# A block of linear attention, causal softmax attention and experts: masked row maxima by VectorE, with a new order of the attention

## The diff under test

- Maxima: no mask products. `mask_bf` becomes 128 x 512, and VectorE reads each length of each head with a `tensor_tensor_reduce` that adds the mask and takes the maximum.
- Shift: the maxima are negated and split as columns (`shift_parts`), then turned by one matmul (`turn_shifts`, rounds marked e in the order), copied by ScalarE and sent by one DMA instead of two.
- Rotation: `hc` and `hs` are formed from the turned, normalised tile in PSUM; the constant shift of h enters by products with `wqk_shift` and `wswap_shift` ahead of it.
- Parts: the second part comes from PSUM on VectorE, the third on GpSimd. The steps of the second gate move behind the unit (2, 2) of the maxima.
- Inverse roots: logarithm and exponential on ScalarE instead of a power on GpSimd, at all five norms.
- Order: ten units of maxima before the first scores; y puts filler matmuls ahead of a unit of maxima.
- Loads: `x` comes laid out by partition; the key bias and three of the modulation blocks have transfers of their own.

```diff
...
-PATTERN = "ffffffffssfzsfzssfzfzssfzsfzssfzfzwfwfwfsssfsfwssfsfsfsssfwfsfsfsssffssswsfswswssscwssswwswswwww"
...
+PATTERN = "ffyfyfyefyyfyyfyyfyyefyyfyyssfzsssfzsfzsfzesssfzwfssfsswefsswsfwsefsssfwssfssfswesfwsswescsswssswsswswsswwww"
...
-                    for s in range(SHIFTS):
-                        if s == 0:
-                            sp.wait_ge(neg_first, e + 1)
-                        else:
-                            sp.wait_ge(m_free, PLACE[("end", e)] + 1)
-                        sp.dma_start(q_st[TERMS + s:TERMS + s + 1, h:h + heads].rearrange("o h (t n) -> o (h t) n", t=T),
-                                     neg[e][0:heads * T, s]).then_inc(shift_in[e], 16)
+                    if e == 0:
+                        sp.wait_ge(first_rows, 1)
+                    else:
+                        sp.wait_ge(round_read, ROUND[("e", e, 0)] + 1)
+                    sp.dma_start(q_st[TERMS:ROWS, h:h + heads].rearrange("s h (t n) -> s (h t) n", t=T),
+                                 neg[e][0:SHIFTS * heads * T]).then_inc(shift_in[e], 16)
...
-                    nc.gpsimd.tensor_tensor(rstd[k][:, tile], ve[k][:, tile], half[:, tile], ALU.pow).then_inc(ln_rstd[k], 1)
...
+                def third_part(i):
+                    (_, n), k = halves(i // 2), i % 2
+                    pool.wait_ge(part_ready[1][k], i // 2 + 1)
+                    pool.wait_ge(rest_ready[k], i // 2 + 1 if k == 0 else 2)
+                    nc.gpsimd.tensor_tensor(parts[k][:, 2, n], rest[k][:, n], parts[k][:, 1, n], ALU.subtract).then_inc(part_ready[2][k], 1)
...
+                def inverse_root(k, lo, hi, n):
+                    act.wait_ge(ln_mean_var[k], hi)
+                    nc.scalar.activation(log_var[k][:, lo:hi], mv[k][:, lo:hi, 1], ACT.Ln, bias=eps[:]).then_inc(ln_log[k], 1)
+                    act.wait_ge(ln_log[k], n)
+                    nc.scalar.activation(rstd[k][:, lo:hi], log_var[k][:, lo:hi], ACT.Exp, scale=-0.5).then_inc(ln_rstd[k], 1)
...
+                nc.scalar.activation(wqk_shift[:], wqkvTs[:, 0:2], ACT.Copy, scale=colmod[:, SBM:SBM + 1]).then_inc(shift_weights, 1)
+                nc.scalar.activation(wswap_shift[:], wswapTs, ACT.Copy, scale=colmod[:, SBM:SBM + 1]).then_inc(shift_weights, 1)
...
-                def second_part(i):
-                    (_, n), k = halves(i // 2), i % 2
-                    act.wait_ge(rest_ready[k], i // 2 + 1)
-                    nc.scalar.activation(parts[k][:, 1, n], rest[k][:, n], ACT.Copy).then_inc(part_ready[1][k], 1)
...
+                def shift_rows(e, src):
+                    n = SHIFTS * ENDS[e][1] * T
+                    return nc.scalar.activation(neg[e][0:n], src[0:n, 0:P], ACT.Copy)
...
+                for (kind, g, k), n in ROUND.items():
+                    act.wait_ge(round_ps, n + 1)
+                    if kind == "e":
+                        shift_rows(g, bank[n % 3]).then_inc(round_read, 1)
+                    else:
+                        exponential(g, k, bank[n % 3]).then_inc(round_read, 1)
...
+                pe.wait_ge(shift_weights, 2)
+                for k in range(2):
+                    if k == 1:
+                        pe.wait_ge(x1_ready, T)
+                    for h in range(2):
+                        _, n = halves(h)
+                        mm(qk_bank[k][h][:, 0:HALF], wqk_shift[:, k], cosT[:, n], stop=False)
+                        mm(qk_bank[k][h][:, 0:HALF], wswap_shift[:, k], sinT[:, n], start=False, stop=False)
...
+                    keep_clock(zeros, slot[:, 0])
+                    if u not in ADDED:
+                        lo = MAX_UNITS[u][0][0] * P
                         for i in range(2):
-                            mm(slot[:, i, lo + qt * P:lo + (qt + 1) * P], ident_bf[:], mask_bf[:], start=(n == 0), stop=False, skip_group_check=True)
-                    for qt, lo in MAX_UNITS[u]:
+                            for n in range(len(MAX_UNITS[u])):
+                                mm(slot[:, i, lo + n * P:lo + (n + 1) * P], ident_bf[:], mask_bf[:, N - P:N], start=(n == 0), stop=False, skip_group_check=True)
+                    for first, (qt, lo) in enumerate(MAX_UNITS[u]):
                         n = (qt + 1) * P
                         for i in range(2):
                             row = slice((h + i) % J * 32, ((h + i) % J + 1) * 32)
-                            last = mm(slot[:, i, lo:lo + n], q_rows[row, g, qt * P:n], k_rows[row, g, 0:n], start=False, skip_group_check=True)
+                            last = mm(slot[:, i, lo:lo + n], q_rows[row, g, qt * P:n], k_rows[row, g, 0:n],
+                                      start=(u in ADDED and first == 0), skip_group_check=True)
...
-                def turn_maxima(e):
-                    at = PLACE[("end", e)]
-                    h, heads = ENDS[e]
-                    pe.wait_ge(m_free, max(PLACE[((h + heads) // 2 - 1, UNITS - 1)] + 1, at - MAX_SLOTS + 1))
-                    nc.tensor.transpose(max_slot[at % MAX_SLOTS][0:heads * T, 0, 0:P], mx[:, h:h + heads].rearrange("p h t -> p (h t)"),
-                                        ident).then_inc(m_ps, 1)
...
+                def turn_shifts(e):
+                    n = SHIFTS * ENDS[e][1] * T
+                    pe.wait_ge(turn_step, 2 * e + 2)
+                    if e == 0:
+                        pe.wait_ge(v_ready, 2)
+                        dst, done = pv_bank, first_turned
+                    else:
+                        dst, done = round_slot(ROUND[("e", e, 0)]), round_ps
+                    mm(dst[0:n, 0:P], turn[e][:, 0:n], ident_bf[:]).then_inc(done, 1)
...
-                def rotate(h):
-                    _, n = halves(h)
-                    dve.wait_ge((h2T_by_dve, h2T_by_act)[h], 1)
-                    nc.vector.tensor_tensor(hc[:, n], h2T[:, n], cosT[:, n], ALU.mult).then_inc(hc_ready, 1)
-                    nc.vector.tensor_tensor(hs[:, n], h2T[:, n], sinT[:, n], ALU.mult).then_inc(hs_ready, 1)
-                dve.wait_ge(colmod_ready, 2)
-                dve.wait_ge(xn2T_ps, 1)
-                nc.vector.tensor_scalar(h2T[:, 0:HALF], xn2T_bank[0][:, 0:HALF], colmod[:, CB:CB + 1], colmod[:, SBM:SBM + 1],
-                                        ALU.mult, ALU.add).then_inc(h2T_by_dve, 1)
-                dve.wait_ge(late_in, 16)
-                rotate(0)
...
+                def second_of(i):
+                    (_, n), k = halves(i // 2), i % 2
+                    dve.wait_ge(part_ready[0][k], i // 2 + 1)
+                    nc.vector.scalar_tensor_tensor(parts[k][:, 1, n], qk_bank[k][i // 2][:, 0:HALF], col(QB + k), parts[k][:, 0, n],
+                                                   ALU.add, ALU.subtract).then_inc(part_ready[1][k], 1)
...
+                def rotate(h):
+                    _, n = halves(h)
+                    dve.wait_ge(xn2T_ps, h + 1)
+                    for dst, turn, ready in ((hc, cosT, hc_ready), (hs, sinT, hs_ready)):
+                        nc.vector.scalar_tensor_tensor(dst[:, n], xn2T_bank[h][:, 0:HALF], colmod[:, CB:CB + 1], turn[:, n],
+                                                       ALU.mult, ALU.mult).then_inc(ready, 1)
+                dve.wait_ge(colmod_ready, 2)
+                dve.wait_ge(late_in, 16)
+                rotate(0)
+                rotate(1)
+                nc.vector.tensor_scalar(h2T[:, HALF:N], xn2T_bank[1][:, 0:HALF], colmod[:, CB:CB + 1], colmod[:, SBM:SBM + 1],
+                                        ALU.mult, ALU.add).then_inc(h2T_by_dve, 1)
...
                     for qt, lo in MAX_UNITS[u]:
-                        last = nc.vector.tensor_reduce(mx[:, h:h + 2, qt], slot[:, :, lo:lo + (qt + 1) * P], AX_X, ALU.max)
+                        n = (qt + 1) * P
+                        if u in ADDED:
+                            for i in range(2):
+                                last = nc.vector.tensor_tensor_reduce(sums[at % 2][:, i * N + lo:i * N + lo + n], slot[:, i, lo:lo + n], mask_bf[:, N - n:N], 1.0, NEG,
+                                                                      ALU.add, ALU.max, mx[:, h + i, qt:qt + 1])
+                        else:
+                            last = nc.vector.tensor_reduce(mx[:, h:h + 2, qt], slot[:, :, lo:lo + n], AX_X, ALU.max)
                     last.then_inc(m_free, 1)
-                def shift_parts(e):
-                    at, n = PLACE[("end", e)], ENDS[e][1] * T
-                    src = max_slot[at % MAX_SLOTS][0:n, 0, 0:P]
-                    dve.wait_ge(m_ps, at + 1)
-                    nc.vector.tensor_scalar(neg[e][0:n, 0], src, -1.0, None, ALU.mult).then_inc(neg_first, 1)
-                    dve.wait_ge(neg_first, e + 1)
-                    nc.vector.scalar_tensor_tensor(neg[e][0:n, 1], src, -1.0, neg[e][0:n, 0], ALU.mult, ALU.subtract).then_inc(m_free, 1)
+                def shift_parts(e, at):
+                    h, heads = ENDS[e]
+                    n = heads * T
```

(72 more changed lines are left out.)

229 lines of the change are left out of this document (122 added, 107 removed).

## The computation

```python
# x: (8, 512, 128) f32; c: (8, 128); 16 heads of 8 channels
mod = silu(c) @ wmod                       # six rows: sa, ca, ga, sb, cb, gb
h = layernorm(x) * (1 + ca) + sa
x = x + ga * linear_attention(h)           # products of per-head states, layernorm, Wo
h = layernorm(x) * (1 + cb) + sb
# the second block, of h:
q_in = rope(h, sin, cos)                   # pairs of channels are rotated
q = q_in @ Wq.T + bq; k = q_in @ Wk.T + bk; v = h @ Wv.T + bv
scores = einsum('bhqd,bhkd->bhqk', q, k) * 8 ** -0.5
scores = where(causal, scores, -inf)
ctx = softmax(scores) @ v
x1 = layernorm(h + ctx @ Wout.T + bout, w1, b1)
# softmax gates over 8 experts, the two largest kept, weighted sum of expert outputs
x = x + gb * layernorm(x1 + moe(x1), w2, b2)
```

## Baseline

| what | value |
|---|---|
| time, median of 2 runs (lowest, highest) | 106.65 us (106.14 to 107.15) |
| the profiled execution: its time / span of its slowest core | 105.07 us / 103.3 us |
| spans of the 8 cores | 99.5 to 103.3 us |
| busy: PE, DVE, ACT, POOL | 86.8, 74.2, 39.5, 49.6 us |
| chain that ended last, by engine | PE 36%, DVE 27%, DMA 17% |

### One profiled run, no edit

The page is one execution under the profiler, slowest core; times in us unless marked ns, Lnnn a source line. Parts: engine busy times, 40 slices in busy tenths (PEclk is TensorE's granted clock), DMA queues, the critical chain, the costliest instruction groups (busy, mean ns, idle before and its releaser), DMA issues.

```text
span 103.3 us, 1638 instructions; the slowest of 8 cores (99.5 to 103.3 us)
## 1 busy us (share of the span) xinstructions
PE 86.8 (84%) x552; PEld 44.5 (43%) x552; DVE 74.2 (72%) x196; ACT 39.5 (38%) x86; POOL 49.6 (48%) x97
## 2 busy tenths in 40 slices
PE   5969997898585699579999999898999897999930
PEld 1339884643461354134433353432233525534920
DVE  4874266698999688939797898975202785799991
ACT  5203313001167128454640785776880002083400
POOL 7989964546569200024240355344751059407450
PEclk9999999999999999999999999999999999999997
DMA  2999930000000725562610610150000000000011
GB/s 46 245 254 277 292 147 0 0 3 0 6 0 11 217 80 132 111 155 75 189 35 3 198 32 10 21 189 1 1 0 6 0 0 0 3 0 0 0 45 56
DMA packets 4390, 7.34 MB, mean 71 GB/s; under 512 B 1115, under 2 KB 3035, under 8 KB 4382
## 3 DMA queue, kind: packets, MB, share of 16 engines
q1 hardware_dynamic: 4238, 7.04, 24.5%
q10 hardware_dynamic: 144, 0.20, 1.0%
HBM read 6.15 MB, written 1.05 MB: 70 GB/s over the span
## 4 chain that ended last, share of the span: by engine, by line
PE 36%; DVE 27%; DMA 17%; issue 5%; SPq 5%; POOL 4%; ACT 3%; POOLq 1%; DVEq 0%
PE psum L553 35%; DMA q_st<-neg 10%; POOL rstd L367 4%; DMA xs<-in_x 4%; DMA qD<-parts 3%; DVE zs L1184 3%; DVE stats L857 3%; SPq L339 2%; DVE mix L1170 2%; DVE hs L1010 2%; ACT probs L535 2%; SPq L326 1%; DVE mv L862 1%; DVE rest L1033 1%; DVE mx L1057 1%
## 5 line engine op out<-in xcount | busy, mean ns | idle before, releaser
L1057 DVE TENSOR_REDUCE mx<-psum 128x2 f32<-128x1024 f32 (+3 forms) x32 | 25.1, 821 | 5.1 <-PE psum L553 4.5
L443 POOL TENSOR_SCALAR_AFFINE_SELECT probs<-probs 128x256 f32<-128x256 f32 (+1 forms) x40 | 14.7, 367 | 29.1 <-ACT probs L535 27.9
L535 ACT ACTIVATE probs<-psum 128x512 f32<-128x512 f32 x40 | 21.3, 599 | 13.7 <-PE psum L553 13.6
L553 PE MATMUL psum<-still 128*128 128x512 bf16 x51 | 16.2, 439 | 1.3 <-DVE still L851 1.3
L553 PE MATMUL psum<-q_st,k_st 128*128 128x384 bf16 (+2 forms) x64 | 13.3, 302 | 3.5 <-DMA q_st<-neg 2.7
L367 POOL TENSOR_TENSOR rstd<-ve,half 128x2 f32<-128x2 f32 (+1 forms) x12 | 8.0, 673 | 11.2 <-DVE ve L867 11.1
L553 PE MATMUL psum<-probs,vaug 128*18 128x512 f32 (+3 forms) x128 | 11.0, 437 | 0.0
L553 PEld LDWEIGHTS psum<-q_st,k_st 128*128 128x128 bf16 x64 | 4.9, 97 | 11.3 <-DMA q_st<-neg 4.0
L553 PEld LDWEIGHTS psum<-still 128*128 128x128 bf16 x51 | 5.3, 110 | 8.1 <-issue 3.9
L553 PE MATMUL psum<-k_rows,q_rows 32*128 32x512 bf16 (+3 forms) x64 | 8.5, 302 | 0.0
L553 PE MATMUL psum<-mask_bf,ident_bf 128*128 128x128 bf16 x64 | 7.6, 220 | 1.1 <-DVE k_rows L1048 0.9
(11 more groups left out here) (163 smaller groups left out, 145.8 us busy)
## 6 DMA issues: line engine op xcount, KB each, us to landing
q_st<-qD SPq DMA_DIRECT2D x4, 288.0 KB
k_st<-kD SPq DMA_DIRECT2D x12, 96.0 KB
late_sb<-in_late SPq DMA_DIRECT2D x1, 896.0 KB, 10.7
vectors_sb<-in_vectors SPq DMA_DIRECT2D x1, 516.0 KB, 7.9
experts_sb<-in_experts SPq DMA_DIRECT2D x1, 516.0 KB, 4.9
early_sb<-in_early SPq DMA_DIRECT2D x1, 512.0 KB, 6.2
pick<-in_picks SPq DMA_DIRECT2D x1, 512.0 KB, 10.2
kD<-parts SPq DMA_DIRECT2D x3, 128.0 KB
```

Source lines behind the costliest of these rows:

```text
L443: nc.gpsimd.affine_select(diag, diag, pattern=pattern, compare_op=ALU.is_ge, fill=0.0, base=0, channel_multiplier=-1).then_inc(masked, 1)
L535: nc.scalar.activation(probs[g % 2][k][:], bank[n % 3], ACT.Exp, scale=SCALE).then_inc(exp_probs, 1)
L553: return nc.tensor.matmul(dst, lhsT, rhs, start=start, stop=stop, **flags)
L1057: last = nc.vector.tensor_reduce(mx[:, h:h + 2, qt], slot[:, :, lo:lo + (qt + 1) * P], AX_X, ALU.max)
```

## A guess before measuring

One dependent chain bounds the time up to the attention; from about 36 us VectorE's row maxima and TensorE share the limit. Terms -5 + 4.3 - 1.5 - 1 = -3.2 us gave 103.5 us, 80% range 100.5 to 108.5.

## Measured

Faster: a run takes 5.9% less time than it did.

The kernel takes 99.71 us (median of 11 runs, 98.27 to 101.47) against 106.43 us before (10 runs): a ratio of 0.9405, 95% interval 0.9326 to 0.9485, or 6.3 us. That is faster than the range of the prediction, and twice the gain that it gave. All ratios here are of undisturbed (fast) runs alone, each against runs of the kernel before made beside it, so they differ a little from the quotient of the medians.

A forecast was written before the change was run, and what follows sets the result against it.

The forecast's parts named there:

- the price of the masked maxima: Attention, VectorE: 64 add-and-maximum operations at 336 to 759 ns, some 33.5 us against 25.1 us, +8.4 us.
- the overlap: Masked maxima on VectorE: overlap of neighbouring operations brings 35.0 us for 16 heads to some 33.5 us.
- the risk of this price on the slow side: Attention: each of 64 add-and-maximum operations costs 100 ns more and VectorE alone bounds it: +6.4 us, about 110 us.
- The stretch of the maxima: Attention, first to last row maxima: 33.7 + 8.4 - 4 = some 38 us.
- 4 us returned from TensorE's queue and the waits: Stretch of the maxima: dropping 64 mask products and narrowing the split of the shifts returns about 4 us.
- The 5.1 us that the prediction called waits for TensorE: Stretch of the maxima before the change: 5.1 us of VectorE's 33.7 us were taken as waits for TensorE.
- The start of the maxima, 5 us earlier: Ahead of the attention: rotation, second part and roots let the maxima start about 5 us earlier, near 31 us.
- the roots: Ahead of the maxima: four GpSimd roots of 0.7 us, two in this row, become short ScalarE pairs.
- The early rotation: Ahead of the maxima: the rotation no longer waits for h2T, part of the 5 us earlier start.
- The lighter queue behind the maxima, 1.5 us: Rest of the attention after the last maxima, 9.8 us before: less queued ahead of it, -1.5 us.
- the tail, 1 us: Kernel's tail, behind the attention: the changed inverse roots give another 1 us.

## Looking back

### Why the prediction was wrong in size

The direction was right (faster), the size was not: 103.5 us was forecast, with 100.5 to 108.5 us as the range, and 99.71 us was measured (ratio 0.9405, 0.9326 to 0.9485).

The measured gain has no single cause. VectorE's last result comes 6.9 us earlier: about 4.0 us of that lie ahead of the maxima, 1.3 us in their stretch, 1.9 us behind it. Two causes are shown by runs. The larger is TensorE's relief from the mask products in the maxima's stretch, bought at a quarter of the forecast price: with the mask products put back on TensorE alone the kernel took 100.37 us (ratio 0.9573, 1.8 us lost), and the stretch 33.94 us instead of 32.20. The other, ahead of the maxima, is above all that GpSimd's work was moved out of VectorE's way: with GpSimd's product and sum, the second gate and the row of h put back between the rotations, the way from the first turn of the normalised tiles to the first maxima took 9.91 us instead of 8.73 (both with the rotation done late, as in the kernel before). Of these 1.2 us, 0.6 us are the first stall alone; in the other 0.6 us the second stall and the three operations put back ahead of it are not separated. The rest of the gain, more than half, is argued from traces or open. These effects overlap, and are not a sum to be read as exact.

GpSimd's constant fills are no part of the gain, though putting them back into the new kernel cost 4.1 us (104.65 us; ratio 0.9788, 0.9579 to 0.9997). Before, the VectorE operation that they can hold up took its usual 0.22 us on six of eight cores; the faster new kernel with the fills put back comes to it while they run, and lost 1.3 to 3.1 us there.

**The step that failed: the price of the masked maxima.** The prediction took 336 to 759 ns for an operation, from single operations with two inputs, and had 33.5 us in all against 25.1 us, +8.4 us. Measured: 286, 421, 554 and 689 ns, running into each other so that a 512-wide one costs 0.61 us from start to start, 27.2 us in all, +2.1 us. The extra read of the accumulator (64 of about 0.08 us) is hidden in the next operation. The term was 6.3 us too large, more than the whole miss of 3.8 us. Some 3.9 us of it are the shorter operations (their sum is 31.1 us, not 35.0), 2.4 us the overlap (3.9 us, not 1.5). The Trainium skill, page "VectorE: DVE Perf Modes", section "Two Vector instructions with no wait between them", says that an operation which also writes its accumulator is two instructions, a main one and a read; the trace agrees, with the read at 0.08 us. The prediction saw the risk of this price on the slow side alone, 100 ns dearer; the measured one lay on the other side.

**The stretch of the maxima.** Forecast: 38 us instead of 33.7, with 4 us returned from TensorE's queue and the waits. Measured: 32.20 us instead of 33.50 (medians of the cores). With +2.1 us of work, 3.4 us were returned: this term was near. With the mask products back on TensorE the stretch was 33.94 us and VectorE waited 5.6 us for TensorE, against 1.7 us without them, so it is TensorE's relief that pays. (The 5.1 us that the prediction called waits for TensorE were idle time of which TensorE ended 4.5 us.) The new order, the column split and the single DMA show no net gain in this stretch (33.94 against 33.50 us, with the second gate's four operations now inside it). So the stretch was forecast to grow by 4.3 us and shrank by 1.3 us, and this 5.6 us outweighs the two terms below that gave less than forecast.

**The start of the maxima, 5 us earlier.** Measured: 4.2 us (35.2 to 31.05 us, medians of the cores), 0.4 us of it from the earlier arrival of x. Near in size, partly by luck: one reason in it was wrong, one was small, and one was missing. The small one is the roots: the pairs on ScalarE take 0.29 and 0.20 us, against the root's 0.70 us on GpSimd. The early rotation, named as a saving, costs about 1 us: with the rotation done late the two stretches around it took 13.98 us instead of 14.93, as its eight products (3.7 us of TensorE) delay the turn. What was missing is GpSimd. Before, two products of VectorE took 1.13 and 1.48 us instead of 0.41 us while GpSimd multiplied, 1.8 us on every core, and the normalisation of the last two tiles of x took 0.5 to 0.8 us longer than after, under GpSimd's products of the keys; both stood in the trace to be read. The Trainium skill, page "SBUF — State Buffer", section "Who interferes with whom", has a VectorE instruction with two SBUF inputs contend with a GpSimd instruction that reads SBUF, and one in a two-port mode contend with any; whichever starts first holds the ports to its end. The traces agree on the two-input case: with GpSimd's work back, VectorE's products took 1.00 and 1.48 us, while a product of two SBUF tensors ran in its usual 0.28 us during a fill, which only writes. A one-input operation of 0.22 us took 3.07 us, to 0.09 us behind the last fill; that fits the two-port case, but no trace shows the mode that it ran in.

**The idle TensorE.** The prediction said nothing of the clock. On four cores of the kernel before, TensorE did next to nothing until x had come (0.37 us of work in 2 us), and the granted clock then fell to 0.50, half of 2.4 GHz, with the Gram matrix still ahead. More fillers alone, on the kernel before, kept the early clock and made the first stretch 0.7 us shorter, but the total did not move (0.9960, 0.9897 to 1.0024); a fall between 33 and 41 us stood on five cores instead of two. With the fills put back on GpSimd in the new kernel, the clock fell behind the stall on six of eight cores (to 0.51 over 4 us of core 3). The two stretches from the arrival of x to the first turn grew by 3.1 and 1.1 us (medians); on the two cores that kept full clock they grew by 1.7 to 1.9 and 0.0 us. So of these 4.2 us some 2.4 are the clock behind the stall, and the rest the stall.

**The lighter queue behind the maxima, 1.5 us, and the tail, 1 us.** Measured: 0.8 us from the last maxima to the last context's read, 0.12 us from there to the gate of the experts, 0.95 us from there to the end. The tail was right in size. That the roots are its cause is not shown: with all roots back on GpSimd the kernel took 99.42 us (0.9472, 0.9363 to 0.9581), 0.7 us more within the noise.

Still open, as not tried by themselves: 1.1 us of the stretch between the first turn and the first maxima (0.9 us of it behind the products of q and k), GpSimd's later products at the first norm, what the new transfers of the weights give, and the 1.9 us behind the maxima.

### What to carry to other kernels

Price an operation in a dense run of its kind by the distance from start to start, not by its busy time alone; here that was 2.4 us of a term that was 6.3 us too large. Test a part against the kernel before as well as against the new one: GpSimd's fills cost the new kernel 4.1 us when put back, though VectorE stood under them on two cores of the old one only. Read a VectorE operation that takes two or three times what its twin takes against GpSimd's timeline before anything else: a cheap gain may be to move GpSimd's work, fills too, to where VectorE has none of the exposed kinds. A part that looks like a shortcut in the chain, here the rotation out of PSUM, has to be charged with the work that it puts ahead of the chain on another engine.

### What the runs showed of the hardware

- GpSimd fills that only write stopped a one-input VectorE operation in SBUF through the rest of one fill and the whole of the next: 3.07 us instead of 0.22, ending 0.09 us behind them. Ahead of it, VectorE operations that read PSUM, and a product of two SBUF tensors (0.28 us), ran at their usual length under the same fill.
- GpSimd filled 128 x 4096 bf16 in 3.51 us and, in the kernel after on core 4, the whole of the same operand, 128 x 8192 bf16 written as two fills of 128 x 2048 f32, in 3.54 us: the fill goes by elements, not bytes.
- Filler matmuls that kept the granted clock up at 10 us did not keep it up between 33 and 41 us: five cores fell there instead of two, and the total was the same.
